# Transposes of gathered expert rows with fp32r operands in place of fp32

**Trace summary.** How to read it: one execution, slowest core, us unless ns; L and a number is a source line. 1 busy time by engine, 2 the same in 40 slices (tenths; PEclk the granted TensorE clock), 3 DMA queues, 4 the chain that set the end, 5 groups by cost and what they waited for, 6 DMA issues and landing times. The chain is left out here.

```text
span 571.9 us, 7793 instructions
## 1 busy us (share of the span) xinstructions
PE 443.0 (77%) x2428; PEld 369.6 (65%) x2428; DVE 408.9 (71%) x736; ACT 352.8 (62%) x533; POOL 217.4 (38%) x179
## 2 busy tenths in 40 slices
PE   0034974788799877999959999979999799999910
PEld 0022653565587655877749889869889688898800
DVE  6999599989899969986866766665766557771100
ACT  6656555566567494555657788875788578883000
POOL 4000000000110002000363888888888888874250
PEclk9997896799889888999969999998999899999965
DMA  7444320424262245005935999998999999998788
GB/s 250 170 156 152 143 73 24 147 75 147 62 147 83 102 147 78 2 1 204 242 105 140 222 229 257 286 269 162 219 220 269 237 227 230 266 144 260 148 143 151
DMA packets 41339, 94.16 MB, mean 165 GB/s; under 512 B 8009, under 2 KB 8137, under 8 KB 41248
## 3 DMA queue, kind: packets, MB, share of 16 engines
q1 hardware_dynamic: 20368, 60.04, 31.9%
q0 software_dynamic: 18352, 29.52, 29.5%
q10 hardware_dynamic: 2592, 4.28, 2.0%
HBM read 72.70 MB, written 38.01 MB: 194 GB/s over the span
## 5 line engine op out<-in xcount | busy, mean ns | idle before, releaser
L1188 POOL DMA_DIRECT2D token_rows<-r_weight x4 | 3.3, 836 | 256.3 <-DVE r_weight L1053 256.3
L1255 POOL DMA_INDIRECT flat_or_gathered<-token_rows,t_gather x64 | 75.3, 1177 | 28.1 <-issue 14.3
L1140 DVE TENSOR_TENSOR parts<-work,parts 128x1024 fp32r<-128x1024 f32 x32 | 39.2, 1225 | 53.9 <-ACT parts L733 53.9
L1270 POOL DMA_INDIRECT out_rows<-y,t_scatter x34 | 59.4, 1747 | 26.3 <-ACT y L774 10.1
L774 ACT ACTIVATE y<-bank,slot_weight 128x512 f32<-128x512 f32 x64 | 43.4, 688 | 32.4 <-PE bank L372 16.9
L370 PE MATMUL bank<-parts,shared_up 128*128 128x512 f32 x128 | 55.4, 433 | 8.4 <-ACT h_relu L658 4.6
L1270 POOL DMA_INDIRECT half_sum<-y,t_scatter x30 | 54.8, 1826 | 17.1 <-issue 8.4
L370 PE MATMUL bank<-shared_down,h_hi 128*128 128x512 f32 x96 | 41.9, 436 | 22.6 <-DVE h_lo L948 19.3
L371 PE MATMUL bank<-parts,shared_up 128*128 128x512 f32 x128 | 53.0, 414 | 0.0
L372 PE MATMUL bank<-parts,shared_up 128*128 128x512 f32 x128 | 52.8, 413 | 0.0
L498 PE MATMUL bank<-ident,flat_or_gathered 128*128 128x128 f32 x256 | 36.7, 290 | 18.0 <-DMA flat_or_gathered<-token_rows,t_gather 17.7
(11 more groups left out here) (194 smaller groups left out, 1321.5 us busy)
## 6 DMA issues: line engine op xcount, KB each, us to landing
work<-upT SPq DMA_DIRECT2D x32, 512.0 KB, 6.2
work<-downT SPq DMA_DIRECT2D x32, 512.0 KB, 5.1
half_sum<-xt_odd SPq DMA_DIRECT2D x9, 512.0 KB, 4.5
work<-kT SPq DMA_DIRECT2D x16, 256.0 KB, 3.3
work<-xT SPq DMA_DIRECT2D x16, 256.0 KB, 3.6
token_rows<-rows_out ACTq DMA_DIRECT2D x16, 256.0 KB, 2.0
work<-half_sum SPq DMA_DIRECT2D x4, 1024.0 KB, 13.4
out_rows<-y POOLq DMA_DIRECT2D x12, 256.0 KB, 6.6
```

The lines of the kernel that those rows point to most:

```text
L1140: dve.tensor_tensor(parts[u % 2][:, 1, 0:UPW], raw[:, u, 0:UPW], parts[u % 2][:, 0, 0:UPW].bitcast(FP), ALU.subtract).then_inc(s_upl, 1)
L1188: pl.dma_start(rows[b * T:(b + 1) * T, C:C + E].rearrange("(i p) e -> p i e", p=P), wsel[:, :, :]).then_inc(s_wst, 16)
L1255: pl.indirect_dma_start(xe[:, u, h, :], None, rows[:, :], bass.IndirectOffsetOnAxis(ap=tgat[:, e * NS + h:e * NS + h + 1], axis=0), bounds ...
L1270: pl.indirect_dma_start(dst[:, :], bass.IndirectOffsetOnAxis(ap=tscat[:, e * NS + h:e * NS + h + 1], axis=0), yb[:, 2 * x + h, :], None, c ...
```

**Timings so far.**

- median of 3 runs: 572.54 us
- profiled execution: 573.59 us
- its span: 571.9 us
- TensorE matmul busy: 443.0 us (77%)
- VectorE busy: 408.9 us (71%)
- ScalarE busy: 352.8 us (62%)
- GpSimd busy: 217.4 us (38%)
- transposes of gathered rows (L498), 256: 36.7 us busy, 290 ns of one
- idle of TensorE just before them: 18.0 us, most of it for the gather
- gathers (L1255), 64: 75.3 us busy, 1177 ns of one

**Task.**

```python
# x: (4, 512, 512); 32 experts, 4 per token, capacity 256, D=512, H=256
hidden = bi_wkv(x, side, side, w, u, cond)            # (4, 512, 512)
flat   = hidden.reshape(2048, 512)
scores = sigmoid(flat @ gate_w.T)
topk_idx, topk_w = route_tokens(scores, bias_corr)    # 4 of 32, by groups
pos    = ...                                          # slot of a token at its expert
xe = zeros((32, 256, 512)).at[e_flat, pos].set(flat[tok], mode='drop')
h  = relu2(einsum('ecd,ehd->ech', xe, up_w))
ye = einsum('ech,edh->ecd', h, down_w)
routed = (where(pos < 256, ye[e_flat, pos], 0) * topk_w).reshape(T, 4, 512).sum(1)
shared = relu2(hidden @ shared_up_w.T) @ shared_down_w.T
return x + routed + shared
```

**Patch.** The slots of the gathered rows get a tensor of their own name with the type fp32r, at the place where the fp32 one also used by the first stage lies. A second identity of type fp32r is made by a VectorE copy. The transposes read both and write to the fp32 bank seen as fp32r. The gather and the read of the slot weights see the slots as fp32.

```diff
-        pool = sb("flat_or_gathered", [P, RAW * NS * ROW])
-        fT = pool[:, 0:2 * NC * T].rearrange("p (b c t) -> p b c t", b=2, c=NC)
-        xe = pool[:, :].rearrange("p (s h r) -> p s h r", s=RAW, h=NS)
+        with nc.sbuf_tensor("flat", [P, RAW * NS * ROW], FP) as flats:
+            fT = flats[:, 0:2 * NC * T].rearrange("p (b c t) -> p b c t", b=2, c=NC)
+        gathered = sb("gathered", [P, RAW * NS * ROW], FR)
+        xe = gathered[:, :].rearrange("p (s h r) -> p s h r", s=RAW, h=NS)
...
         ident = sb("ident", [P, P])
+        ident_r = sb("ident_for_slots", [P, P], FR)
...
-                            ins = pe.transpose(tbank[n][:, o:o + P], xe[:, u, h, c * P:(c + 1) * P], ident[:, :])
+                            ins = pe.transpose(tbank[n][:, o:o + P].bitcast(FR), xe[:, u, h, c * P:(c + 1) * P], ident_r[:, :])
...
             def make_table():
 
 
+                link(dve.tensor_copy(ident_r[:, :], ident[:, :]))
                 dve.wait_ge(s_idx, B)
...
-                dve.tensor_copy(wx[:, u, :][:, :, None], xe[:, u, :, bass.ds(e + C, 1)]).then_inc(s_wx, 1)
+                dve.tensor_copy(wx[:, u, :][:, :, None], xe[:, u, :, bass.ds(e + C, 1)].bitcast(FP)).then_inc(s_wx, 1)
...
-            seq(pl.memset(pool[:, 2 * NC * T:], 0.0))
+            seq(pl.memset(flats[:, 2 * NC * T:], 0.0))
...
-                    pl.indirect_dma_start(xe[:, u, h, :], None, rows[:, :],
+                    pl.indirect_dma_start(xe[:, u, h, :].bitcast(FP), None, rows[:, :],
```

**Predicted.** The prediction took TensorE to bound the expert stage before 330 us and GpSimd's gather and scatter issue after it; 572.5 - 1.9 (faster transposes) + 0.1 (identity copy) gave about 571 us, range 564 to 576.

**Effect.** Run time went up by 0.99%.

The changed kernel took 573.75 us, the median of 20 executions (569.65 to 577.99), the kernel before 570.96 us over as many (563.25 to 577.51). The comparison's ratio is 1.0099 with a 95% interval of 1.0069 to 1.0129. It leaves out executions more than 1.5% above the fastest of their own kernel, which cuts the upper part of the wide spread of the kernel before and nothing of the other; the ratio of the two plain medians is 573.75 / 570.96 = 1.0049. So the change costs between a half and one per cent, 3 to 6 us. The profiled executions of both happen to be almost equally long, spans of 571.9 and 572.2 us: from these two profiles the difference itself can't be read, only what moved inside.

What follows compares the result with a forecast made beforehand.

Steps and rivals of the forecast that it cites:

- from 330 us on GpSimd sets the pace: Expert stage from about 330 us: issue of gathers and scatters, four per expert, sets the pace at 7.06 us per expert.
- TensorE's saving becomes a wait for gathers: Expert stage behind 330 us: time saved on transposes turns into a longer TensorE wait for gathers, with no gain.
- GpSimd's 7.06 us per expert: Expert stage, 450 to 480 us: 17 GpSimd instructions in 30 us, at four per expert, make 7.06 us per expert.
- waits only for its own issue: Between 450 and 480 us GpSimd, 25.11 us busy plus 17 gaps of 0.30 us, waited almost only for its own issue.
- 65 ns per fp32r transpose: Expert stage transposes: if cost goes by columns, about 65 ns each in place of 118 ns, 0.42 us less per expert.
- 14 us of TensorE time: All 256 transposes of the expert stage: the total saving on TensorE, most of it off the path.
- forecast gain of 1.9 us on the path: Expert stage before 330 us, 4.5 experts, where TensorE is busy 29.12 of 30 us: 1.9 us saved.
- slower case: Transposes: fp32r weight loads at 0.2 us add 0.66 us per expert, kernel about 578 us; slower by over 1%, chance 0.12.
- faster case: Expert stage: GpSimd's long issues only mirror TensorE's pace, all 13 to 14 us come through, 559 us; faster by over 1%, chance 0.20.
- The new copy: Making the second identity: adds a tenth of a microsecond or so.

Runs made afterwards that it cites:

- another fp32r kernel: Kernel after with the fp32r identity behind all other buffers, so none moves, and copied by GpSimd among its constants; 574.76 us, ratio 1.0112 to the kernel before.
- the second profile of the kernel after: Profile of the unchanged kernel after, run once more on the same chip as three variants; timed at 574.53 us, ratio 1.0119 to the kernel before.

**Why the prediction was right about the pace and wrong in its sign.**

**The main cause.** The kernel became slower, by 2.8 us in the medians. The change made TensorE's step shorter, 6.50 to 6.33 us per expert, in a stage whose pace GpSimd sets with the gathers and scatters, and this made GpSimd's own cycle longer: from its first scatter to its last gather it took 196.1 in place of 194.0 us, with 32.7 us idle in both. A gather or scatter that starts while VectorE runs a subtraction with both operands in SBUF is held until that one ends: a gather took 2.06 us in place of 1.04, a scatter 2.74 in place of 1.58. With these subtractions left out of both kernels each took 16 us less than before (555.9 and 555.3 against 571.8 us), and fp32r cost nothing any more. With them in place fp32r was 2.8 us slower by the medians of 20 executions (573.8 against 571.0 us) and 4.6 us slower when both were timed again (574.5 against 569.9 us). When the fp32r transposes were padded by two repeats per expert to TensorE's old step, the kernel was back at 570.2 us.

By the Trainium skill, "SBUF — State Buffer", section "SBUF: two separate sides", VectorE and GpSimd arbitrate for one pair of SBUF ports, which whoever starts first keeps for its whole instruction; a VectorE instruction with two SBUF inputs takes part against a GpSimd one that reads SBUF. Where VectorE is first, the trace agrees: the hold ends with VectorE's instruction (in the kernel after 443.69 + 1.22 = 444.91, and the gather that began at 443.80 ran its bare 1.04 us from about 444.8), and a subtraction with one operand in a bank held nothing. Where GpSimd is first, it differs: the 45 weight subtractions of the kernel after that began during a gather or scatter took at most 1.23 us, against 1.22 us of those that met none.

**Right: from 330 us on GpSimd sets the pace, and TensorE's saving becomes a wait for gathers.** Over the whole stage the idle time before the transposes that a gather's landing ended grew from 17.7 to 24.2 us. With one gather per expert taken away GpSimd was no longer the slowest, and the same change brought 5.3 us (557.2 to 551.9 us).

**Wrong: GpSimd's 7.06 us per expert were taken as fixed.** The prediction let TensorE's saving behind 330 us turn into waiting and nothing else. This is the step that turned the sign: GpSimd's gathers and scatters took 191.8 us in the profile after against 189.5 before. The 7.06 us are a bare cycle of 6.5 us (without the subtractions a gather takes 1.05 us, a scatter 1.60, and four gaps of 0.30 come with them) and the holds by VectorE, some 20 us over 32 experts (189.5 us of gathers and scatters before, 169.4 us without the subtractions). The prediction read "waits only for its own issue" as "untouched by the others", but a hold is booked as busy time of the GpSimd instruction, not as a wait. The sign of it stood in the spread: gathers from 1.00 to 2.12 us for one and the same work. What falls into a hold depends on the phase between VectorE, which follows TensorE, and GpSimd. With the holds removed the undisturbed steps were 6.50 us of TensorE and about 6.5 us of GpSimd with fp32, so that the two nearly kept their phase, a slip of 0.03 us per expert; with fp32r it was 0.2 us. That the faster slip, and the waits and restarts that it brings, is what puts more starts into holds is argued from this, not shown: with the holds in place the fp32 kernel slips and waits too (up to 4.01 us at once), and three profiles with each step average 187.3 and 189.9 us of GpSimd time, with spreads that overlap. A second way stays open beside it. At the end of waits of 2.8 to 4.0 us TensorE's granted clock fell to 0.50 for 3.4 us; this did not stop GpSimd in the two profiles of before and after, but in one of another fp32r kernel 1.8 us of pauses came with it, and the fp32r kernels' mean clock was lower (0.916 and 0.918 against 0.924).

**Wrong in size: 65 ns per fp32r transpose, 14 us of TensorE time.** The cost did not go by columns. Back to back the starts stand 0.085 us apart against 0.109 us, so an fp32r transpose costs 85 ns and saves 24 ns where 53 were forecast. That was 0.17 us per expert and 5.3 us in all. The prediction scaled the cost from matmuls of 256 columns (0.12 us, where its rows show starts 0.11 us apart); none of the rows that it went by had fp32r with 128. This alone would have made the forecast gain of 1.9 us on the path about 0.8 us (4.5 experts at 0.17 us).

**The ways in which it could have come out otherwise.** The prediction's slower case was a weight load of fp32r at 0.2 us; the load took 0.14 us as before, so the loss came another way. Its faster case was that GpSimd's long issues only mirror TensorE's pace. It was half right, as their length does depend on the other engines' timing, but with the opposite effect. The median of 573.75 us lay in the range of 564 to 576 us.

**The new copy and the moved buffers** cost nothing that can be measured: with fp32 transposes put back and both kept, the kernel took 569.4 against 569.9 us.

**What to carry to other kernels.**

Before an instruction that is off the path is made faster, look at the engine that is on it: if the same instruction there shows several durations, find what runs beside the long ones, since that "busy" time is a wait that can grow. Here the all-SBUF subtractions of VectorE were worth up to 16 us and the transposes at most 5 us, and the smaller gain can be had only once GpSimd is not the slowest. When two engines run in nearly equal cycles, a change of either may cost time without adding work anywhere, so it is to be timed with enough executions for half a per cent.

**What the runs showed of the hardware.**

- A start of an indirect DMA on GpSimd (128 rows of 2 KB) took 1.05 us for a gather and 1.57 to 1.64 us for an accumulating scatter, with 0.30 us between two. If it started during a VectorE `tensor_tensor` with both operands in SBUF, what was left of that was added, up to 1.17 us in the profiles of before and after; a VectorE `tensor_tensor` with one operand in a bank added nothing (at most 0.15 us, 23 starts in each profile), nor did one that began after the DMA instruction. The hold is booked as busy time of the GpSimd instruction.
- VectorE's conversion of a tile in SBUF to fp32r, written to SBUF again, holds such an instruction too: in the fp32r kernel without the subtractions a gather that started at 337.02 us, 0.06 us into one of 0.43 us, took 1.30 us.
- 128x128 transposes start every 0.109 us with fp32 and every 0.085 us with fp32r, back to back at the full clock, while the fp32r matmuls of 256 columns beside them start every 0.11 to 0.12 us.
- At the end of waits of 2.8 to 4.0 us TensorE's granted clock fell from 1.00 to 0.50 (2.4 to 1.2 GHz) for 3.4 us, twice each in the profiles of before and after. One wait of 3.45 us in the second profile of the kernel after had no such fall.
- The kernel before spreads over 12.8 us in 11 executions, its versions without the subtractions over 2.9 us (fp32) and 5.7 us (fp32r) in 6 each. That the holds make this spread was not tested by itself.
